# The first loads of a four-sequence transformer kernel: one rotation table, four early blocks on two queues, and two key masks shared by two engines

## The chip, the cores and the metric

The kernel runs on all 8 cores of one Trainium2 chip, each with 4 of the 32 sequences; the cores exchange nothing. The metric is device microseconds of the slowest core. A core has TensorE (PE) for matrix products, VectorE (DVE), ScalarE (ACT), GpSimd (POOL) and SyncE (SP). SP and ACT each issue DMAs into a queue of their own; in the profile SP's is q1 and ACT's is q10. Engines meet on semaphores, and each works through its own list strictly in order.

## The reference, cut to what matters

For x and ctx of shape (32, 128, 128):

```python
x = x + L0_xattn(layernorm(x), ctx, ctx)   # 16 heads of 8, rotation of q and k, softmax over all 128 keys
x = x + L0_ffn(layernorm(x))               # 8 experts, the best 2 weighted
x = x + L1_xattn(layernorm(x), ctx, ctx)   # the same with biases, window of 64 keys back
x = x + L1_ffn(layernorm(x))               # ternary weights, 8-bit activations, gelu

# inside L0_xattn
q, k, v = q @ Wq, k @ Wk, v @ Wv
qh, kh = rope(split(q)), rope(split(k))
score = einsum('bhqd,bhkd->bhqk', qh, kh) / sqrt(8)
out = softmax(score) @ vh
```

## The kernel before, in words

A unit u is one sequence in one attention layer: units 0 to 3 are the four sequences in layer 0, 4 to 7 the same in layer 1. Every engine has one list of steps, written out by hand (`keep_warm(10, "xn", 0); turn_xn(0); ...`), and that order is the schedule. Each step waits on the semaphores that it needs; `unseen` drops waits that are already known to be met.

The inputs come in ten packs, each one DMA of 128 rows, one for each partition. A pack holds several small tensors side by side, and its semaphore `loaded[p]` says that the whole of it has arrived. SP issues a, b, d, f, g, i in this order and then three biases, ACT issues c, e, h, j. Pack a has x of sequence 0 and an identity; b has ctx of sequence 0, the key weights and the keys' rotation table; c the query weights, the queries' rotation table (with 1/sqrt(8) in it) and the head mask `hmask`; d x and ctx of sequence 1; e x and ctx of sequences 2 and 3 and the value weights. The rest is for later: f small tensors and the output weights, g and h the experts' weights (1 MB each), i the last block's weights, j all of layer 1.

At the start, for unit 0: DVE takes the statistics of x (`norm_stats`, `norm_moments`), POOL forms 1/sqrt(var + eps) (`norm_eps`, `inverse_std`), DVE normalises, PE transposes (`turn_xn`), ACT copies it back (`xnT_out`), and PE multiplies it with the query weights (`project_q`). The key product (`project_k`) needs only ctx. DVE rotates both (`rotate_k`, `rotated_k`, `rotate_q`, `rotated_q`; the product by the table, then the sum of its halves). A row group of 32 partitions holds four heads; `K4[u]` (Kmasked in the profile) holds K four times, each time with three heads of each group zeroed by `hmask`, so that one product gives the scores of 4 heads (`scores`). The masks of units 0 and 1 are made by ACT in four instructions (`mask_keys_act`), those of the others by POOL in one (`mask_keys`). The maxima over the keys (`maxima`, nmax) are DVE's; they go back to PE, which forms transposed scores less their maximum (`scores_turned`, with Qmasked), ACT takes exponentials (P), and `weighted` multiplies them by V. Matrix products on a constant tile (`keep_warm`, tile warm) fill PE where it would wait in the first 14 us. V of layer 0 is zeroed by DVE (`zero_values`) and layer 1's by POOL (`constants(2)`, `constants(3)`); `constants(4)` then writes layer 0's columns of ones.

DVE's list at the start is: zero_values, norm_stats(0, 0), norm_moments(0, 0), normalise(0), rotate_k(0), rotated_k(0), rotate_q(0), norm_stats(0, 1), rotated_q(0), norm_moments(0, 1), rotate_k(1), norm_stats(0, 2), rotated_k(1), norm_stats(0, 3), norm_moments(0, 2), normalise(1), maxima(0, 0), ... Here norm_stats(0, 1) waits for pack d and norm_stats(0, 2) for pack e:

```python
if unseen(dve, loaded["adee"[s]], 16):
    dve.wait_ge(loaded["adee"[s]], 16)
```

Of the kernel before, what the change touches and what calls it, by code (L numbers as in the profile page):

```python
# [10 lines left out]
ALU = mybir.AluOpType  # L11
# [4 lines left out]
B_ALL, S, D = 32, 128, 128  # L16
B = B_ALL // NCORES
H = 16
DH = D // H
# [13 lines left out]
ROWS = 4  # L33
# [56 lines left out]
    "a": (("x0", D), ("ident", 128)),  # L90
    "b": (("ctx0", S), ("wk0", 2 * D), ("ropek0", 2 * 128)),
    "c": (("wq0", 2 * D), ("ropeq0", 2 * 128), ("hmask", PER_ROW), ("pick", PER_ROW)),
    "d": (("x1", D), ("ctx1", S), ("identb", 64)),
# [4 lines left out]
    "i": (("fw1", F), ("fw2", FC * D)),  # L98
    "j": (("wk1", 2 * D), ("wq1", 2 * D), ("wv1", D), ("rope1", 4 * 128), ("mask", ROWS * 2 * 64), ("bq", 2), ("bk", 2),
          ("bv", 1)),  # L100
# [4 lines left out]
def build(nc, t, out):  # L105
    ctx = ExitStack()
    with ctx:
# [20 lines left out]
        wq, wk, wv = [split("wq0", 2), split("wq1", 2)], [split("wk0", 2), split("wk1", 2)], [packed("wv0"), packed("wv1")]  # L128
        rope_q = [split("ropeq0", 2), split("rope1", 4)[:, 0:2, :]]
        rope_k = [split("ropek0", 2), split("rope1", 4)[:, 2:4, :]]  # L130
        ident, iota, hmask, picksmall, wg = (packed(name) for name in ("ident", "iota", "hmask", "pick", "wg"))
# [142 lines left out]
        k4_ready = sem("k4_ready")  # L274
        k4_on_act = sem("k4_on_act")
        v_ps = sem("v_ps")
        v_sb = sem("v_sb")
# [139 lines left out]
        @block.sync  # L417
        def _(sp):
            for p in "abdfgi":
                sp.dma_start(packs[p][:, :], t[f"pack_{p}"]).then_inc(loaded[p], 16)  # L420
            sp.dma_start(bo[:, :], t["bo"].broadcast_to([128, D])).then_inc(loaded_bo, 16)
            sp.dma_start(fb1[:, :], t["fb1"].broadcast_to([128, F])).then_inc(loaded_fbias, 16)
            sp.dma_start(fb2[:, :], t["fb2"].broadcast_to([128, D])).then_inc(loaded_fbias, 16)

            for s in range(B):
                sp.wait_ge(f_out, s + 1)
                sp.dma_start(out[:, s, :], yout[s][:, :]).then_inc(out_done, 16)
            sp.wait_ge(out_done, 16 * B)

        @block.gpsimd  # L430
        def _(pool):
# [10 lines left out]
            def constants(i):  # L442
                if i == 4:
                    if unseen(pool, v_zeroed, 1):
                        pool.wait_ge(v_zeroed, 1)
                if i == 5:
                    if unseen(pool, consts_set, ZEROS_SET):
                        pool.wait_ge(consts_set, ZEROS_SET)
                buffer, value = [(msplit[:, :, :].bitcast(F32), 0.0), (absmax[:, :, :], 1.0), (V[1][:, 0:2, :], 0.0), (V[1][:, 2:4, :], 0.0),
                                 (per_head[0][:, :, :, DH], 1.0), (per_head[1][:, :, :, DH], 1.0)][i]  # L450
                pool.memset(buffer, value).then_inc(consts_set, 1)
# [22 lines left out]
            def mask_keys(u):  # L474
# [4 lines left out]
                if unseen(pool, k_ready, run_of(L, s) + 1):  # L479
# [3 lines left out]
                                   ).then_inc(k4_ready, 1)  # L483

            def mask_queries(u):
                if unseen(pool, loaded["c"], 16):
                    pool.wait_ge(loaded["c"], 16)
                if unseen(pool, q_ready, u + 1):
                    pool.wait_ge(q_ready, u + 1)
                if unseen(pool, st_ps, PAIRS * (u - 3)):  # L490
                    pool.wait_ge(st_ps, PAIRS * (u - 3))
                pool.tensor_tensor(Q4[u % 4][:, :, :], Q[u][:, :].unsqueeze(1).broadcast_to([128, PER_ROW, 128]),  # L492
                                   hmask.unsqueeze(2).broadcast_to([128, PER_ROW, 128]), ALU.mult
                                   ).then_inc(q4_ready, 1)

            def rotate_k1(j):
                L, first, n = KEYS[j]
                if unseen(pool, k_biased, layer1_run(j) + 1):
                    pool.wait_ge(k_biased, layer1_run(j) + 1)
                pool.tensor_tensor(ktmp[j][:, :, :].rearrange("p a (b t) -> p a b t", b=n),  # L500
                                   kbias[j][:, :, :].rearrange("p a (b t) -> p a b t", b=n),
                                   rope_k[L].unsqueeze(2).broadcast_to([128, 2, n, 128]), ALU.mult
                                   ).then_inc(k_turning, 1)
# [78 lines left out]

            constants_small(); constants(0); constants(1); constants(2); constants(3); norm_eps(0, 0)
            inverse_std(0, 0); constants(4); norm_eps(0, 1); inverse_std(0, 1); norm_eps(0, 2); inverse_std(0, 2)
            spread_pick(); mask_queries(0); mask_queries(1); mask_keys(2); norm_eps(0, 3); mask_keys(3)
# [13 lines left out]
        def _(pe):  # L599
# [58 lines left out]
            def project_q(u):  # L658
                L, _ = sequence(u)
                if u == 0:  # L660
                    if unseen(pe, loaded["c"], 16):
                        pe.wait_ge(loaded["c"], 16)
                if L == 1:
# [28 lines left out]
            def scores(u):  # L692
# [4 lines left out]
                if u in KEYS_ON_ACT:  # L697
                    if unseen(pe, k4_on_act, KEYS_ON_ACT.index(u) + 1):
                        pe.wait_ge(k4_on_act, KEYS_ON_ACT.index(u) + 1)
                else:  # L700
# [238 lines left out]

            keep_warm(10, "xn", 0); turn_xn(0); keep_warm(8, "k", 0); project_k(0); project_q(0); keep_warm(6, "xn", 2); project_k(1)  # L940
            scores(0); keep_warm(3, "xn", 2); turn_xn(1); project_k(2); keep_warm(1, "xn", 2); turn_xn(2)
            project_q(1); project_v(0); project_q(2); turn_max(0); scores(1); scores_turned(0); scores(2)
# [26 lines left out]
        def _(act):  # L969
            def second_queue():  # L970
                for p in "cehj":
                    act.dma_start(packs[p][:, :], t[f"pack_{p}"]).then_inc(loaded[p], 16)
# [182 lines left out]
        def _(dve):  # L1155
            def zero_values():
                dve.memset(V[0][:, :, :], 0.0).then_inc(v_zeroed, 1)

# [38 lines left out]
            def rotate_k(j):  # L1197
                L, first, n = KEYS[j]
                if unseen(dve, k_ps, j + 1):
                    dve.wait_ge(k_ps, j + 1)  # L1200
                if unseen(dve, loaded["bj"[L]], 16):
                    dve.wait_ge(loaded["bj"[L]], 16)
                dve.tensor_tensor(ktmp[j][:, :, :].rearrange("p a (b t) -> p a b t", b=n),
                                  bank("k", j)[:, 0:2 * n * 128].rearrange("p (a b t) -> p a b t", a=2, b=n),
                                  rope_k[L].unsqueeze(2).broadcast_to([128, 2, n, 128]), ALU.mult
                                  ).then_inc(k_turning, 1)
# [8 lines left out]
            def rotate_q(u):  # L1215
# [7 lines left out]
                both = qbias[u % 2][:, :, :] if L else bank("q", u)[:, 0:256].rearrange("p (a t) -> p a t", a=2)  # L1223
                dve.tensor_tensor(qtmp[u % 2][:, :, :], both, rope_q[L], ALU.mult).then_inc(q_turning, 1)

# [251 lines left out]
def constants():  # L1477
# [15 lines left out]
    for L, f in enumerate(freqs):  # L1493
# [10 lines left out]
    out["hmask"] = ((p[:, None] // DH) % PER_ROW == np.arange(PER_ROW)[None, :]).astype(np.float32)  # L1504
    row = (p % 32)[:, None]
# [68 lines left out]
```

## Time and profile before

| | |
|---|---|
| median of 3 runs (lowest, highest) | 112.67 us (112.36, 113.62) |
| profiled execution, its own time | 111.53 us |
| its span on the slowest core, the others | 109.3 us, 108.3 to 109.3 us |
| busy share PE, DVE, ACT, POOL | 91%, 66%, 55%, 47% |
| data read by a core | 5.30 MB |
| chain that ended last | PE 47%, DVE 15%, issue 9%, ACT 9%, POOL 8%, DMA 8% |

The span runs from the first to the last instruction of a core; the profiled execution's own time is 2.2 us longer. PE is busy nearly all the time from 10 us on, but in the first 10 us part of that is `keep_warm`. The 8% of DMA in the chain are one piece at the start.

### The profile page before, as it was taken

The numbers are of one execution on the slowest core, as the hardware profiler recorded it, in microseconds if no ns is written. First come the engines' busy times: TensorE is split into PE (matmuls) and PEld (weight loads), VectorE is DVE, ScalarE is ACT, GpSimd is POOL, SyncE is SP. The second block draws the span as 40 slices with busy tenths as digits, with TensorE's granted clock in tenths as the row PEclk, the third lists the DMA queues.
The fourth block names the chain that finished last, engine by engine and source line by source line (L and its number), as shares of the span: only waits on it lengthen the run. The fifth ranks groups of instructions, "written<-read, shape, count | busy, mean of one in ns | idle before, by whom it ended". The sixth has DMA issues, their size and how long they took to land.

```text
span 109.3 us, 2921 instructions; the slowest of 8 cores (108.3 to 109.3 us)
## 1 busy us (share of the span) xinstructions
PE 99.7 (91%) x1104; PEld 69.7 (64%) x1104; DVE 72.0 (66%) x245; ACT 59.8 (55%) x149; POOL 51.2 (47%) x101
## 2 busy tenths in 40 slices
PE   6998995898999999999999999999889989799771
PEld 2264582474786889979999986595446537433440
DVE  5415999765962425529573868998975427999871
ACT  5004354465579483364466563281287388598970
POOL 8600768104704262968941448930999004362000
PEclk9999999999999999999999999999999999999997
DMA  3999999700000000000000000000000000000012
GB/s 59 196 248 315 297 325 301 191 19 6 0 0 0 6 3 3 0 6 0 0 0 0 0 6 0 0 3 6 0 0 6 0 6 0 0 3 0 0 30 72
DMA packets 2462, 5.75 MB, mean 53 GB/s; under 512 B 272, under 2 KB 1424, under 8 KB 2192
## 3 DMA queue, kind: packets, MB, share of 16 engines
q1 hardware_dynamic: 1872, 3.07, 9.9%
q10 hardware_dynamic: 576, 2.50, 8.1%
q8 instruction: 9, 0.15, 0.5%
q14 instruction: 5, 0.04, 0.1%
HBM read 5.30 MB, written 0.26 MB: 51 GB/s over the span
## 4 chain that ended last, share of the span: by engine, by line
PE 47%; DVE 15%; issue 9%; ACT 9%; POOL 8%; DMA 8%; SPq 1%; DVEq 0%; ACTq 0%; POOLq 0%
PE PS L869 12%; PE PS L884 11%; DMA pack_d<-in_pack_d 8%; DVE nmax L1235 6%; PE PS L721 4%; PE PS L780 4%; PE PS L753 3%; POOL Qmasked L492 3%; ACT hact L1113 2%; ACT P L1044 2%; PE PS L654 2%; POOL fw1q L539 1%; PE PS L855 1%; POOL fw2q L539 1%; DVE pack_e L1342 1%
## 5 line engine op out<-in xcount | busy, mean ns | idle before, releaser
L1235 DVE TENSOR_REDUCE nmax<-PS 128x8 f32<-128x1024 f32 x16 | 19.1, 1219 | 3.9 <-PE PS L721 3.8
L1085 ACT ACTIVATE hid<-PS,pack_f 128x128 f32<-128x128 f32 (+1 forms) x48 | 16.4, 401 | 8.7 <-PE PS L869 8.4
L1044 ACT ACTIVATE P<-PS 128x1024 f32<-128x1024 f32 x16 | 15.9, 1027 | 5.4 <-PE PS L761 5.4
L462 POOL TENSOR_SCALAR var_eps<-moments 128x1 f32<-128x1 f32 x16 | 3.6, 227 | 28.5 <-DVE moments L1175 28.4
L869 PE MATMUL PS<-xgT,pack_g 128*128 128x128 f32 (+1 forms) x96 | 16.7, 312 | 0.0
L884 PE MATMUL PS<-pack_h,hid 128*128 128x128 f32 x128 | 16.7, 276 | 0.0
L884 PEld LDWEIGHTS PS<-pack_h,hid 128*128 128x128 f32 x128 | 15.6, 192 | 0.2
L869 PEld LDWEIGHTS PS<-xgT,pack_g 128*128 128x128 f32 x96 | 13.8, 191 | 0.8
L721 PE MATMUL PS<-Kmasked,Q 32*128 32x512 f32 x64 | 9.1, 639 | 1.9 <-DVE nmax L1235 1.5
L608 PE MATMUL PS<-warm 128*128 128x512 bf16 x28 | 9.0, 469 | 1.0 <-POOL warm L435 1.0
L471 POOL TENSOR_TENSOR rstd<-var_eps,minus_half 128x1 f32<-128x1 f32 x16 | 9.0, 568 | 0.6
L753 PE MATMUL PS<-Qmasked,K 32*128 32x512 f32 x64 | 9.0, 632 | 0.1
L492 POOL TENSOR_TENSOR Qmasked<-Q,pack_c 128x512 f32<-128x512 f32 x8 | 8.2, 1040 | 1.0 <-DVE Q L1229 1.0
L780 PE MATMUL PS<-P,V 128*32 128x128 f32 x256 | 8.4, 276 | 0.0
L987 ACT COPY xnT<-PS 128x128 f32<-128x128 f32 x8 | 2.1, 261 | 9.3 <-PE PS L619 9.2
L780 PEld LDWEIGHTS PS<-P,V 128*32 128x32 f32 x256 | 6.4, 109 | 1.1 <-issue 0.3
L1342 DVE SCALAR_TENSOR_TENSOR pack_e<-PS,comb,pack_e 128x128 f32<-128x128 f32 x16 | 5.5, 346 | 2.1 <-PE PS L884 1.7
L608 PEld LDWEIGHTS PS<-warm 128*128 128x128 bf16 x28 | 3.0, 115 | 5.3 <-issue 3.0
L481 POOL TENSOR_TENSOR Kmasked<-K,pack_c 128x512 f32<-128x512 f32 x6 | 6.2, 1039 | 0.4 <-DVE K L1212 0.4
L500 POOL TENSOR_TENSOR ktmp<-kbias,pack_j 128x512 f32<-128x512 f32 x2 | 2.5, 1270 | 6.5 <-ACT kbias L1011 6.5
L1342 DVE SCALAR_TENSOR_TENSOR pack_a<-PS,comb,pack_a 128x128 f32<-128x128 f32 x8 | 2.7, 344 | 4.2 <-PE PS L884 4.0
L761 PEld LDWEIGHTS PS<-mT,pick 32*128 32x128 bf16 x128 | 2.8, 93 | 4.3 <-issue 4.3
(175 smaller groups left out, 192.3 us busy)
## 6 DMA issues: line engine op xcount, KB each, us to landing
pack_h<-in_pack_h ACTq DMA_DIRECT2D x1, 1024.0 KB, 12.0
pack_g<-in_pack_g SPq DMA_DIRECT2D x1, 1024.0 KB, 18.2
pack_j<-in_pack_j ACTq DMA_DIRECT2D x1, 834.5 KB, 18.1
pack_i<-in_pack_i SPq DMA_DIRECT2D x1, 512.0 KB, 18.4
pack_b<-in_pack_b SPq DMA_DIRECT2D x1, 320.0 KB, 6.0
pack_e<-in_pack_e ACTq DMA_DIRECT2D x1, 320.0 KB, 8.2
pack_c<-in_pack_c ACTq DMA_DIRECT2D x1, 260.0 KB, 4.9
fb<-in_fb SPq DMA_DIRECT2D x1, 256.0 KB, 16.7
```

The costliest lines, as they stand in the source:

```text
L471: pool.tensor_tensor(rstd[:, ln, s:s + 1], var_eps[:, ln, s:s + 1], minus_half[:, :], ALU.pow).then_inc(rstd_ready[ln], 1)
L492: pool.tensor_tensor(Q4[u % 4][:, :, :], Q[u][:, :].unsqueeze(1).broadcast_to([128, PER_ROW, 128]), hmask.unsqueeze(2).broadcast_to([128, ...
L608: pe.matmul(bank(*use)[:, 0:512], warm[:, :], warm[:, :].unsqueeze(1).broadcast_to([128, 4, 128]), start=True, stop=True)
L721: mm = pe.matmul(into[r], Q[u][row_group(r), :], K4[u][row_group(r), :, :], start=(L == 0), stop=True, skip_group_check=True)
L753: pe.matmul(into[r], K[L][row_group(r), s, :], Q4[u % 4][row_group(r), :, :], start=(L == 0), stop=False, skip_group_check=True)
L780: mm = pe.matmul(bank("o", u)[32 * i:32 * i + 32, 128 * p:128 * p + 128], V[L][:, s, first:first + 32], P[u % 4][:, h, :], start=(a == 0), ...
L869: mm = pe.matmul(bank("hid", g, e)[:, c * n * 128:(c + 1) * n * 128], w1[:, e, c * 128:(c + 1) * 128], xgT[g][:, :, :], start=True, stop=T ...
L884: mm = pe.matmul(bank("y", g, e)[:, b * 128:(b + 1) * 128], hid[expert(g, e) % HID_BUFFERS][:, c, b, :], w2[:, e, c, :], start=(c == 0), s ...
L1044: act.activation(P[u % 4][:, 8 * p:8 * p + 8, :], bank("turned", u, p).rearrange("p (h q) -> p h q", h=8), ACT.Exp).then_inc(exp_ready, 1)
L1085: act.activation(hid[expert(g, e) % HID_BUFFERS][:, c, 0:n, :], bank("hid", g, e)[:, c * n * 128:(c + 1) * n * 128].rearrange("p (b q) -> ...
L1235: dve.tensor_reduce(nmax[:, u, 8 * p:8 * p + 8], bank("max", u, p).rearrange("p (h k) -> p h k", h=8), AX.X, ALU.max, negate=True).then_in ...
L1342: dve.scalar_tensor_tensor(x, bank("y", g, e)[:, b * 128:(b + 1) * 128], comb[:, first + b, e:e + 1], x, ALU.mult, ALU.add).then_inc(m_y_a ...
```

## The change

The rotation tables of query and key become one (pack c), and the factor 1/sqrt(8) moves into `hmask`, which multiplies K in the scores and Q in the turned scores. With it pack j of layer 1 loses 256 of its 1669 columns. The query weights get a pack of their own, q. SP now issues a, c, d, e, f, g, i; ACT issues b and q ahead of its table load, then j and then h. In columns of 4 bytes, b goes from 640 to 384 and c from 520 to 264, q has 256; in KB, b is 192, c 132 and q 128.

Of the masks of units 0 and 1, ACT makes the first two copies and POOL the other two in one instruction (`mask_keys_half`), and PE waits for both. PE's list begins with six warm products, project_k(0), three warm ones, turn_xn(0), two, project_q(0), two, project_k(1), two, scores(0). DVE zeroes three quarters of V first, and the last quarter behind rotated_k(0); POOL's constants(3) goes behind inverse_std(0, 0).

```diff
-    "b": (("ctx0", S), ("wk0", 2 * D), ("ropek0", 2 * 128)),
-    "c": (("wq0", 2 * D), ("ropeq0", 2 * 128), ("hmask", PER_ROW), ("pick", PER_ROW)),
+    "b": (("ctx0", S), ("wk0", 2 * D)),
+    "c": (("rope0", 2 * 128), ("hmask", PER_ROW), ("pick", PER_ROW)),
+    "q": (("wq0", 2 * D),),
...
-    "j": (..., ("rope1", 4 * 128), ...
+    "j": (..., ("rope1", 2 * 128), ...
...
-            for p in "abdfgi":
+            for p in "acdefgi":
                 sp.dma_start(packs[p][:, :], t[f"pack_{p}"]).then_inc(loaded[p], 16)
...
-                    if unseen(pool, v_zeroed, 1):
-                        pool.wait_ge(v_zeroed, 1)
+                    if unseen(pool, v_zeroed, 2):
+                        pool.wait_ge(v_zeroed, 2)
...
+            def mask_keys_half(u):
+                L, s = sequence(u)
+                if unseen(pool, loaded["c"], 16):
+                    pool.wait_ge(loaded["c"], 16)
+                if unseen(pool, k_ready, run_of(L, s) + 1):
+                    pool.wait_ge(k_ready, run_of(L, s) + 1)
+                half = PER_ROW // 2
+                pool.tensor_tensor(K4[u][:, half:, :], K[L][:, s, :].unsqueeze(1).broadcast_to([128, half, 128]),
+                                   hmask[:, half:].unsqueeze(2).broadcast_to([128, half, 128]), ALU.mult
+                                   ).then_inc(k4_half, 1)
...
-            constants_small(); constants(0); constants(1); constants(2); constants(3); norm_eps(0, 0)
-            inverse_std(0, 0); constants(4); norm_eps(0, 1); inverse_std(0, 1); norm_eps(0, 2); inverse_std(0, 2)
+            constants_small(); constants(0); constants(1); constants(2); norm_eps(0, 0)
+            inverse_std(0, 0); constants(3); mask_keys_half(0); constants(4); norm_eps(0, 1); inverse_std(0, 1); mask_keys_half(1); norm_eps(0, 2); inverse_std(0, 2)
...
-            keep_warm(10, "xn", 0); turn_xn(0); keep_warm(8, "k", 0); project_k(0); project_q(0); keep_warm(6, "xn", 2); project_k(1)
-            scores(0); keep_warm(3, "xn", 2); turn_xn(1); project_k(2); keep_warm(1, "xn", 2); turn_xn(2)
+            keep_warm(6, "xn", 0); project_k(0); keep_warm(3, "xn", 0); turn_xn(0); keep_warm(2, "q", 0); project_q(0)
+            keep_warm(2, "xn", 2); project_k(1); keep_warm(2, "xn", 2); scores(0); keep_warm(3, "xn", 2); turn_xn(1); project_k(2); keep_warm(1, "xn", 2); turn_xn(2)
...
-                for i in range(PER_ROW):
+                for i in range(PER_ROW // 2):
                     mm = act.activation(K4[u][:, i, :], K[L][:, s, :], ACT.Copy, scale=hmask[:, i:i + 1])
...
-            first_table(); second_queue(); xnT_out(0); mask_keys_act(0); xnT_out(1); mask_keys_act(1); xnT_out(2)
+            second_queue("bq"); first_table(); second_queue("jh"); xnT_out(0); mask_keys_act(0); xnT_out(1); mask_keys_act(1); xnT_out(2)
...
-            zero_values(); norm_stats(0, 0); norm_moments(0, 0); normalise(0); rotate_k(0); rotated_k(0)
+            zero_values(0, 3); norm_stats(0, 0); norm_moments(0, 0); normalise(0); rotate_k(0); rotated_k(0); zero_values(3, 1)
...
-        q_scale = np.float32(DH ** -0.5)
-        tables = np.stack([cc * q_scale, ss * q_scale, cc, ss], 0)
+        tables = np.stack([cc, ss], 0)
...
-    out["hmask"] = (...).astype(np.float32)
+    out["hmask"] = (...).astype(np.float32) * np.float32(DH ** -0.5)
```

SP's list at the start of the program, before; each row is one DMA, with the partitions and the columns of 4 bytes that it fills:

```order
L420 DMA pack_a<-in_pack_a 128x256
L420 DMA pack_b<-in_pack_b 128x640
L420 DMA pack_d<-in_pack_d 128x320
L420 DMA pack_f<-in_pack_f 128x424
L420 DMA pack_g<-in_pack_g 128x2048
L420 DMA pack_i<-in_pack_i 128x1024
```

SP's list there now:

```order
L421 DMA pack_a<-in_pack_a 128x256
L421 DMA pack_c<-in_pack_c 128x264
L421 DMA pack_d<-in_pack_d 128x320
L421 DMA pack_e<-in_pack_e 128x640
L421 DMA pack_f<-in_pack_f 128x424
L421 DMA pack_g<-in_pack_g 128x2048
L421 DMA pack_i<-in_pack_i 128x1024
```

Pack e has come to SP as its fourth DMA, behind d. ACT's list at the start, before, down to its first masks:

```order
L977 ACT_TABLE_LOAD
L977 ACTIVATE first_exp<-first_exp 128x2 [waits consts_small]
L972 DMA pack_c<-in_pack_c 128x520
L972 DMA pack_e<-in_pack_e 128x640
L972 DMA pack_h<-in_pack_h 128x2048
L972 DMA pack_j<-in_pack_j 128x1669
L987 COPY xnT0<-PS 128x128 [waits xnT_ps]
L1003 ACTIVATE Kmasked0<-K0,pack_c 128x128 [waits k_ready,loaded_c]
L1003 ACTIVATE Kmasked0<-K0,pack_c 128x128 x3
```

ACT's list there now:

```order
L986 DMA pack_b<-in_pack_b 128x384
L986 DMA pack_q<-in_pack_q 128x256
L991 ACT_TABLE_LOAD
L991 ACTIVATE first_exp<-first_exp 128x2 [waits consts_small]
L986 DMA pack_j<-in_pack_j 128x1413
L986 DMA pack_h<-in_pack_h 128x2048
L1001 COPY xnT0<-PS 128x128 [waits xnT_ps]
L1017 ACTIVATE Kmasked0<-K0,pack_c 128x128 [waits k_ready,loaded_c]
L1017 ACTIVATE Kmasked0<-K0,pack_c 128x128
```

The third DMA of ACT's queue is now the wide pack j, the fourth the wide pack h. DVE's list from unit 0's rotation on, before:

```order
L1203 TENSOR_TENSOR ktmp0<-PS,pack_b 128x256 [waits loaded_b,k_ps]
L1212 TENSOR_TENSOR K0<-ktmp0 128x128 [waits k_turning]
L1224 TENSOR_TENSOR qtmp0<-PS,pack_c 128x256 [waits loaded_c,q_ps]
L1170 BN_STATS stats<-pack_d 128x6 [waits loaded_d]
L1229 TENSOR_TENSOR Q0<-qtmp0 128x128 [waits q_turning]
L1175 BN_AGGR moments<-stats 128x2 [waits stats_ready0]
L1203 TENSOR_TENSOR ktmp1<-PS,pack_b 128x256 [waits k_ps]
L1170 BN_STATS stats<-pack_e 128x6 [waits loaded_e]
L1212 TENSOR_TENSOR K0<-ktmp1 128x128 [waits k_turning]
```

DVE's list there now:

```order
L1217 TENSOR_TENSOR ktmp0<-PS,pack_c 128x256 [waits loaded_c,k_ps]
L1226 TENSOR_TENSOR K0<-ktmp0 128x128 [waits k_turning]
L1171 MEMSET V0 128x528
L1238 TENSOR_TENSOR qtmp0<-PS,pack_c 128x256 [waits q_ps]
L1184 BN_STATS stats<-pack_d 128x6 [waits loaded_d]
L1243 TENSOR_TENSOR Q0<-qtmp0 128x128 [waits q_turning]
L1189 BN_AGGR moments<-stats 128x2 [waits stats_ready0]
L1217 TENSOR_TENSOR ktmp1<-PS,pack_c 128x256 [waits k_ps]
L1184 BN_STATS stats<-pack_e 128x6 [waits loaded_e]
L1226 TENSOR_TENSOR K0<-ktmp1 128x128 [waits k_turning]
```

A quarter of the zeroing has come in, the key's table is now in pack c, and the statistics on packs d and e stand where they stood.

## Rows read from the trace of the kernel before

**Rows 1.** The chain that ended last, first 20 us: start, us, what.

```profile
1.64 8.40 DMA pack_d<-in_pack_d
...
16.96 2.30 DVE nmax L1235 x2
...
19.40 1.14 PE PS L721 x8
```

**Rows 2.** Timeline, first 14 us: start, us, engine, instruction, idle before and releaser.

```profile
0.72 1.28 ACT L977 ACT_TABLE_LOAD   x1 [0.72 <-PEq L1567]
...
0.73 0.38 SPq L420 DMA_DIRECT2D pack_a<-in_pack_a  x1
...
0.98 4.43 PE L608 MATMUL PS<-warm 128*128 128x512 bf16 x10 [0.98 <-POOL warm L435]
...
1.54 0.45 ACTq L972 DMA_DIRECT2D pack_e<-in_pack_e  x1
...
2.02 0.45 ACTq L972 DMA_DIRECT2D pack_h<-in_pack_h  x1
2.10 0.43 SPq L420 DMA_DIRECT2D pack_f<-in_pack_f  x1
...
5.54 1.89 PE L608 MATMUL PS<-warm 128*128 128x512 bf16 x8
...
8.76 1.28 ACT L1003 ACTIVATE Kmasked<-K,pack_c 128x128 f32<-128x128 f32 x4 [2.76 <-DVE K L1212]
10.06 0.29 DVE L1170 BATCH_NORM_STATS2 stats<-pack_d 128x6 f32<-128x128 f32 x1 [1.07 <-DMA pack_d<-in_pack_d]
...
10.27 0.28 DVE L1229 TENSOR_TENSOR Q<-qtmp 128x128 f32<-128x128 f32 x1
...
11.17 0.28 DVE L1170 BATCH_NORM_STATS2 stats<-pack_e 128x6 f32<-128x128 f32 x1
...
12.32 0.57 POOL L471 TENSOR_TENSOR rstd<-var_eps,minus_half 128x1 f32<-128x1 f32 x1
...
12.56 1.06 PE L654 MATMUL PS<-pack_e,pack_b 128*128 128x128 f32 x8
...
13.21 0.34 DVE L1180 TENSOR_SCALAR xn<-pack_e,moments,rstd 128x128 f32<-128x128 f32 x1
...
13.42 1.04 POOL L492 TENSOR_TENSOR Qmasked<-Q,pack_c 128x512 f32<-128x512 f32 x1
...
13.78 0.61 PE L671 MATMUL PS<-xnT,pack_c 128*128 128x128 f32 x4
```

**Rows 3.** DMA issues: KB, and us from issue to landing.

```profile
pack_h<-in_pack_h ACTq DMA_DIRECT2D x1, 1024.0 KB, 12.0
...
pack_e<-in_pack_e ACTq DMA_DIRECT2D x1, 320.0 KB, 8.2
...
pack_f<-in_pack_f SPq DMA_DIRECT2D x1, 212.0 KB, 12.1
```

**Rows 4.** DMA queues over 0 to 8.5 us: packets, MB, share of 16 engines.

```profile
q10 hardware_dynamic: 314, 0.83, 42.3%
q1 hardware_dynamic: 433, 0.63, 33.2%
```

**Rows 5.** The same over 0 to 12 us.

```profile
q10 hardware_dynamic: 427, 1.65, 53.2%
q1 hardware_dynamic: 557, 0.85, 29.0%
```

**Rows 6.** The same over 0 to 14 us.

```profile
q10 hardware_dynamic: 482, 1.98, 51.9%
q1 hardware_dynamic: 618, 1.18, 33.0%
```

**Rows 7.** The same over the span, and the granted clock in 40 slices (page).

```profile
PEclk9999999999999999999999999999999999999997
...
q10 hardware_dynamic: 576, 2.50, 8.1%
```

More of the change, by code:

```diff
@@ L98 @@
     "i": (("fw1", F), ("fw2", FC * D)),
-    "j": (("wk1", 2 * D), ("wq1", 2 * D), ("wv1", D), ("rope1", 4 * 128), ("mask", ROWS * 2 * 64), ("bq", 2), ("bk", 2),
+    "j": (("wk1", 2 * D), ("wq1", 2 * D), ("wv1", D), ("rope1", 2 * 128), ("mask", ROWS * 2 * 64), ("bq", 2), ("bk", 2),
           ("bv", 1)),
@@ L128, in build @@
         wq, wk, wv = [split("wq0", 2), split("wq1", 2)], [split("wk0", 2), split("wk1", 2)], [packed("wv0"), packed("wv1")]
-        rope_q = [split("ropeq0", 2), split("rope1", 4)[:, 0:2, :]]
-        rope_k = [split("ropek0", 2), split("rope1", 4)[:, 2:4, :]]
+        rope = [split("rope0", 2), split("rope1", 2)]
         ident, iota, hmask, picksmall, wg = (packed(name) for name in ("ident", "iota", "hmask", "pick", "wg"))
@@ L275, in build @@
         k4_on_act = sem("k4_on_act")
+        k4_half = sem("k4_half")
         v_ps = sem("v_ps")
@@ L501, in rotate_k1 @@
                                    kbias[j][:, :, :].rearrange("p a (b t) -> p a b t", b=n),
-                                   rope_k[L].unsqueeze(2).broadcast_to([128, 2, n, 128]), ALU.mult
+                                   rope[L].unsqueeze(2).broadcast_to([128, 2, n, 128]), ALU.mult
                                    ).then_inc(k_turning, 1)
@@ L660, in project_q @@
                 if u == 0:
-                    if unseen(pe, loaded["c"], 16):
-                        pe.wait_ge(loaded["c"], 16)
+                    if unseen(pe, loaded["q"], 16):
+                        pe.wait_ge(loaded["q"], 16)
                 if L == 1:
@@ L699, in scores @@
                         pe.wait_ge(k4_on_act, KEYS_ON_ACT.index(u) + 1)
+                    if unseen(pe, k4_half, KEYS_ON_ACT.index(u) + 1):
+                        pe.wait_ge(k4_half, KEYS_ON_ACT.index(u) + 1)
                 else:
@@ L969, in _, with second_queue @@
         def _(act):
-            def second_queue():
-                for p in "cehj":
+            def second_queue(those):
+                for p in those:
                     act.dma_start(packs[p][:, :], t[f"pack_{p}"]).then_inc(loaded[p], 16)
@@ L1155, in _, with zero_values @@
         def _(dve):
-            def zero_values():
-                dve.memset(V[0][:, :, :], 0.0).then_inc(v_zeroed, 1)
+            def zero_values(first, n):
+                dve.memset(V[0][:, first:first + n, :], 0.0).then_inc(v_zeroed, 1)
             def norm_stats(ln, s):
@@ L1200, in rotate_k @@
                     dve.wait_ge(k_ps, j + 1)
-                if unseen(dve, loaded["bj"[L]], 16):
-                    dve.wait_ge(loaded["bj"[L]], 16)
+                if unseen(dve, loaded["cj"[L]], 16):
+                    dve.wait_ge(loaded["cj"[L]], 16)
                 dve.tensor_tensor(ktmp[j][:, :, :].rearrange("p a (b t) -> p a b t", b=n),
                                   bank("k", j)[:, 0:2 * n * 128].rearrange("p (a b t) -> p a b t", a=2, b=n),
-                                  rope_k[L].unsqueeze(2).broadcast_to([128, 2, n, 128]), ALU.mult
+                                  rope[L].unsqueeze(2).broadcast_to([128, 2, n, 128]), ALU.mult
                                   ).then_inc(k_turning, 1)
@@ L1223, in rotate_q @@
                 both = qbias[u % 2][:, :, :] if L else bank("q", u)[:, 0:256].rearrange("p (a t) -> p a t", a=2)
-                dve.tensor_tensor(qtmp[u % 2][:, :, :], both, rope_q[L], ALU.mult).then_inc(q_turning, 1)
+                dve.tensor_tensor(qtmp[u % 2][:, :, :], both, rope[L], ALU.mult).then_inc(q_turning, 1)
             def rotated_q(u):
@@ L1503, in constants @@
     p = np.arange(128)
-    out["hmask"] = ((p[:, None] // DH) % PER_ROW == np.arange(PER_ROW)[None, :]).astype(np.float32)
+    out["hmask"] = ((p[:, None] // DH) % PER_ROW == np.arange(PER_ROW)[None, :]).astype(np.float32) * np.float32(DH ** -0.5)
     row = (p % 32)[:, None]
@@ L1545 @@
         "fw2": [a["L1_ffn_W2"].T.reshape(FC, 128, D).transpose(1, 0, 2)],
-        "ropeq0": [consts["rope"][:, 0, 0:2]], "ropek0": [consts["rope"][:, 0, 2:4]], "rope1": [consts["rope"][:, 1]],
+        "rope0": [consts["rope"][:, 0]], "rope1": [consts["rope"][:, 1]],
         **{name: [consts[name]] for name in ("ident", "identb", "mask", "hmask", "pick", "iota")},
```

## The prediction

> **What bounds the kernel now.** I read the chain of waits first, since the change touches the first 15 us alone. It begins with one transfer: pack d is issued at 1.64 and lands at 10.04 [rows 1]. Next the timeline. DVE stands idle for 1.07 us until d lands and takes its statistics at 10.06; only behind that comes the sum that finishes Q of unit 0 (10.27), though the mask of its keys was under way from 8.76 [rows 2]. So unit 0's own path has slack, and d sets the start. From there the chain is DVE's, nearly without a gap, to the maxima that end at 19.26, where PE takes over with the scores of unit 2 at 19.40 [rows 1]. Among DVE's first steps behind d is a second one that needs data: the statistics of sequence 2 out of pack e, at 11.17 [rows 2]. Pack e had been issued at 1.54 and landed 8.2 us later, at 9.74 [rows 2, 3], so it costs nothing now, with 1.43 us to spare. Everything that I count hangs on when d and e land, and so I went to the DMA queues last.
>
> **How the two queues share.** ACT's queue has 576 packets in all [rows 7] for four packs, so a pack is 144 packets whatever its width. From 8.5 to 14 us q1 moves 618 - 433 = 185 packets with 0.55 MB, and q10 482 - 314 = 168 with 1.15 MB [rows 4, 6]. The queues take turns packet by packet, and wide rows get more of the bandwidth. Pack f shows what that means for a narrow pack: 212 KB, issued at 2.10, landing at 14.20, together with the 1024 KB of pack h, issued at 2.02 and landing at 14.02 [rows 2, 3]. Both were in their queue's place behind d and e, and f went at h's pace.
>
> A pack lands later than the average engine has moved it. q1 had moved its first three packs (432 packets) at 8.5 [rows 4] and d landed at 10.04, 1.5 us later; 576 packets were reached at 12.6, between 557 at 12 and 618 at 14 [rows 5, 6], and f landed 1.6 later. I take 1.6.
>
> **The change, part by part. Pack e, the term that decides.** It moves from second on ACT's queue, beside b and d, to fourth on SP's, beside j and h. It is complete when q1 has moved 4 x 144 = 576 packets. By then q1 carries a, c, d, e = 740 KB = 0.76 MB. Now a and b are issued almost together, since SP issues a at 0.73 and ACT could start at 0.72, where its table load began [rows 2]; so q10 has no late start and keeps 168/185 = 0.91 of q1's pace or better: 525 to 576 packets, and I take 530. These are b, q and j whole (192 + 128 + 706.5 KB = 1.05 MB) and 98 of the 144 packets of h (0.71 MB). Together that is 1106 packets and 2.52 MB. Before, 2.48 to 2.50 MB had been moved at 12.0 (1.65 + 0.85) and 1100 packets at 14.0 [rows 5, 6]. By bytes alone the average is reached at 12.0, by packets alone at 14.1. As row width dominates there, I take 12.5, nearer to the bytes, and e lands at 12.5 + 1.6 = 14.1, against 9.74 now. The low bound: q10 stays 119 packets behind q1, as at 8.5 [rows 4]; 457 packets, 1.99 MB, reached by bytes at 10.3 (between rows 4 and 5), lands at 11.9. The high bound is by packets alone, 14.1 + 1.6 = 15.7.
>
> DVE then takes the statistics of sequence 2 at about 14.1 instead of 11.17: **+2.9 us**, bounds +0.7 and +4.5. DVE has no order in which it could pass this step: the sum for K of unit 1, the normalising of unit 1 and the maxima of unit 0 all stand behind it. From 11.17 to 19.26 its list is the same and was dense, so the whole row of work moves, and PE's scores of unit 2 with it. PE has its project_k(2) behind pack e too. I find nothing later that takes the shift back: the wait at 19.40 is on DVE's own maxima, and PE's chain follows directly from there.
>
> **Pack d** stays third on SP's queue, behind 260 KB instead of 448, but next to it q10 now carries b, q and most of j instead of c and e. With 432 + 400 packets and 0.43 + 0.87 = 1.30 MB the average is at 8.0 by bytes (1.46 MB at 8.5 [rows 4]) and at 9.8 by packets (747 at 8.5, 984 at 12 [rows 4, 5]). I take 8.3, so it lands at 9.9 instead of 10.04. Its bounds, 9.6 to 11.4, stay ahead of e in every case but the last; its worth is zero while e ends later.
>
> **The small packs.** b, c and q are moved when each queue has done two narrow packs, and land near 7. The first K and Q are then done before 9 us, about 1 us sooner than now, into a wait for d: 0. The extra two warm products between project_k(1) and scores(0) (2 x 1.89/8 = 0.47 us [rows 2]), the quarter of the zeroing on DVE and the earlier key product fall into that wait or into e's: 0.
>
> **The masks.** ACT's four took 1.28 us, two take 0.64 [rows 2]; POOL's instruction for all four copies has the size of Qmasked, 1.04 us, so the half is about 0.52. Unit 0's mask is done long before d. For unit 1 the half stands on POOL ahead of norm_eps(0, 2), which with the rstd behind it (0.57, ending at 12.89) feeds xn of sequence 2 at 13.21 [rows 2]; there are 0.3 us of slack. K of unit 1 is there some 0.4 us before norm_eps can start, so the half pushes it back by 0.1 to 0.2 us, inside the slack. Qmasked, at 13.42, slips by as much, and nothing on DVE reads it. Sum 0, bounds -0.1 and +0.3. The cover is DVE's maximum; without it the half would cost its 0.5.
>
> **The sum.** +2.9 + 0 + 0 = +2.9. The profiled execution's 111.53 (span 109.3 and 2.2 around it) becomes 114.4. The median of the runs is 112.67, 1.1 above the profiled one; the shift counts from there: 115.6, rounded to **115.5**.
>
> **Rivals.** (1) *The queues share by bytes.* Then e needs 740 KB on each queue, 1.52 MB, reached at 8.7, and lands at 10.3; d lands before 9, so DVE would get to e's statistics by then. The gain is 11.17 - 10.3 = 0.9 us, time 111.8; with a lag of 1.0 instead of 1.6 it is 1.5 us, time 111.2. This is the way in which the change gets faster: smaller blocks, all early. Against it: pack f would have landed near 11, not at 14.20, since equal bytes give it only 820 KB beside it.
>
> (2) *Turns of a whole pack, e ahead of h.* If each engine empties a pack's packets from one queue before it turns to the other, e comes behind j but before h: 740 + 1026.5 KB = 1.81 MB, reached at 9.7, landing at 11.3. That is +0.1, time 112.8. The landing of f together with h speaks against it here as well; the order of the first turn could differ, though, and with h first e would land as late as in my forecast.
>
> The Trainium skill, DMA: Bandwidth & Descriptors, "Queues, rings and completion order", says that an engine goes round-robin between the queues that have work, and that it drains a packet of some 9 to 17 descriptors before it switches. It speaks against this change in either reading: a small pack on the other queue is not served for its size. Taken literally, with 9 of this kernel's packets to an engine and pack, it gives rival 2, 112.8 against my 115.5; the landing of f agrees with the finer turns.
>
> (3) *PE cools.* e's delay leaves PE idle for some 2 us, from about 12 to 14, and there are 19 warm products instead of 28. The granted clock reads full in every slice but the last [rows 7], yet the first ten warm products take 4.43/10 = 0.44 us each and the next eight 0.24 [rows 2], so PE ran at 1.2 GHz before it ran at 2.4. If it falls back while e is awaited, the products behind e (1.06 + 0.61 us up to project_q(1) [rows 2]) take twice that before DVE can rotate Q of unit 1: +1.7 more, 117.2. Against it: PE sits idle for 1.46 us before 19.40, and that group takes 1.14 us there [rows 1] as elsewhere; the idle time here is longer by half.
> The Trainium skill, TensorE: Matmul & The Clock Gate, "HAM oscillation", describes just that, a wait for a transfer that throttles PE again. No row of before shows it.
>
> **How the numbers follow.** Forecast 0.66, of which 0.04 ends under +1.13 us (the low bound); rival 1 0.12, half of it over 1% faster; rival 2 0.10; rival 3 0.12. One per cent, 1.13 us, is about what can be told from no change. Faster 0.06, same 0.06 + 0.10 + 0.04 = 0.20, slower 0.74. The range starts at rival 2's 112.8, leaving rival 1 out, and ends at 117.6, above the forecast's high bound (112.67 + 4.5 = 117.2) and amid rival 3.
>
> **What would show it.** In the profile after: DVE's statistics on pack e wait for pack_e, 2 to 4 us, and the chain of waits begins with pack_e instead of pack_d; e lands near 14 beside h's packets; K of unit 0 is done before 8.5; PE is idle before turn_xn(1); the scores of unit 2 start near 22.3 instead of 19.40, and everything behind keeps that distance. If e lands before 11, the sharing was read wrongly and the kernel is not slower. If e lands at 14 and the end moves by less, something behind it had slack that I do not see.

## The result, and the profile after

The changed kernel takes 117.61 us (median of 4 runs, 116.66 to 117.81) against 112.52 us for the kernel before (112.18 to 113.62): ratio 1.0418, 95% interval 1.033 to 1.051, so 4.2% slower. The prediction said 115.5 us and slower, with a range up to 117.6, so that the measured time lies at the very end of it. The profiled execution took 117.81 us, with a span of 115.7 us on the slowest core, 7; the cores lie between 113.2 and 115.7, where they were between 108.3 and 109.3. Now and then an execution of any of these kernels shows a lower granted clock on cores of one die and takes some per cent longer; it is left out of the ratios.

The chain of waits of the kernel after, first 26 us (start, us, what), answers to [rows 1]:

```profile
2.10 12.47 DMA pack_e<-in_pack_e
14.57 0.02 issue
14.59 0.29 DVE stats L1184
...
15.90 0.47 PE PS L631
16.38 1.71 PE PS L666 x8
...
19.58 1.71 PE PS L697 x8
21.29 0.80 PE PS L683 x4
...
25.75 1.14 PE PS L735 x8
```

It begins with pack e instead of pack d. And from 15.90 to 22 it runs through PE, where before it ran through DVE. The scores of unit 2 start at 25.75 instead of 19.40, 6.35 us later, and the end of the span is 6.4 us later: all of it arises before 26 us, and nothing gives it back. The 6.4 us are the distance of the two slowest cores' spans; the medians of the runs are 5.1 us apart.

The timeline, with DVE's wait for the pack, the key products for sequences 2 and 3, and the two scores that follow (answering to [rows 2]):

```profile
9.71 0.29 DVE L1184 BATCH_NORM_STATS2 stats<-pack_d 128x6 f32<-128x128 f32 x1 [1.75 <-DMA pack_d<-in_pack_d]
...
14.59 0.29 DVE L1184 BATCH_NORM_STATS2 stats<-pack_e 128x6 f32<-128x128 f32 x1 [3.69 <-DMA pack_e<-in_pack_e]
...
15.90 0.47 PE L631 MATMUL PS<-pack_a,xn 128*128 128x128 f32 x1 [3.21 <-DVE xn L1194]
...
16.17 1.92 PE L666 MATMUL PS<-pack_e,pack_b 128*128 128x128 f32 x8
...
22.07 1.14 PE L735 MATMUL PS<-Kmasked,Q 32*128 32x512 f32 x8
```

DVE stands idle for 3.69 us. The eight products on pack e take 1.92 us; they took 1.06 in [rows 2]. The second score group comes at 22.07; before, it came at 15.72:

```profile
15.72 1.14 PE L721 MATMUL PS<-Kmasked,Q 32*128 32x512 f32 x8
```

The DMA issues (KB, us from issue to landing) and the queues over 0 to 12 us answer to [rows 3] and [rows 5]:

```profile
pack_h<-in_pack_h ACTq DMA_DIRECT2D x1, 1024.0 KB, 13.0
...
pack_j<-in_pack_j ACTq DMA_DIRECT2D x1, 706.5 KB, 8.9
...
pack_e<-in_pack_e SPq DMA_DIRECT2D x1, 320.0 KB, 12.5
...
pack_d<-in_pack_d SPq DMA_DIRECT2D x1, 160.0 KB, 8.0
```

```profile
q10 hardware_dynamic: 522, 1.78, 57.8%
q1 hardware_dynamic: 570, 0.76, 25.6%
```

The 320 KB of pack e took 12.5 us instead of 8.2 and land at 14.57, beside the 1024 KB of pack h, which was issued at 2.12 and lands at 15.12. At 12 us SP's queue has moved 570 packets, nearly the four packs a, c, d, e, and ACT's 522, the turns packet by packet of the forecast, with more than twice the bytes on ACT's side.

The clock has changed as well. The page's row for the granted clock, and the windows of core 7 (PE busy, the clock is the figure after POOL's):

```profile
PEclk9999965799999999999999999999999999999997
```

```profile
8.00:9.70 1.70, 0.00 (x0) 0.00 (x0) 0.00 (x0) 0.00 (x0) 0.00 (x0) 1.00 1.03 282
9.70:12.70 3.00, 2.97 (x17) 1.16 (x17) 1.00 (x4) 0.00 (x0) 0.78 (x2) 1.00 0.99 291
12.70:15.90 3.20, 0.00 (x0) 0.00 (x0) 1.31 (x6) 0.00 (x0) 0.75 (x2) 0.87 0.94 298
15.90:21.60 5.70, 5.70 (x26) 5.44 (x27) 3.93 (x9) 1.40 (x5) 3.22 (x5) 0.50 0.72 236
21.60:24.00 2.40, 2.40 (x28) 1.24 (x31) 1.71 (x4) 0.58 (x2) 1.04 (x2) 0.94 0.00 0
```

PE is idle for 3.2 us, the clock falls from 2.4 to 1.2 GHz, and 5.7 us of products behind pack e run at half speed. The granted clock is 0.50 over that stretch. All eight cores show such a stretch, between 12 and 22 us. It does not always begin in the wait for pack e: core 0 was idle for 1.85 us before pack d and is at half speed from 12 us on, while it works, whereas core 3 was idle for 2.10 us before pack d and kept the full clock until the wait for e.

### The profile page after: what moved, and what is told of

The parts are those of the page before. It is cut to its first block, busy times and chain, and to the rows that moved or that the text cites. A ratio compares the mean times of both kernels' runs of the same rounds, so it can differ in the third digit from the quotient of the medians.

```text
span 115.7 us, 2905 instructions; the slowest of 8 cores (113.2 to 115.7 us)
## 1 busy us (share of the span) xinstructions
PE 101.0 (87%) x1095; PEld 71.6 (62%) x1095; DVE 72.9 (63%) x246; ACT 58.8 (51%) x145; POOL 52.4 (45%) x103
## 4 chain that ended last, share of the span: by engine, by line
PE 50%; DVE 15%; DMA 11%; issue 9%; POOL 8%; ACT 4%; SPq 1%; DVEq 0%; POOLq 0%; ACTq 0%
PE PS L883 11%; PE PS L898 11%; DMA pack_e<-in_pack_e 11%; PE PS L735 5%; DVE nmax L1249 4%; PE PS L794 3%; PE PS L767 3%; POOL Qmasked L504 3%; PE PS L683 2%; PE PS L666 2%; PE PS L697 2%; ACT P L1058 2%; DVE absmax L1435 2%; POOL fw1q L551 1%; PE PS L869 1%
## 5 line engine op out<-in xcount | busy, mean ns | idle before, releaser
L620 PE MATMUL PS<-warm 128*128 128x512 bf16 x19 | 6.9, 477 | 1.0 <-POOL warm L436 1.0
L631 PE MATMUL PS<-pack_a,xn 128*128 128x128 f32 x8 | 2.5, 335 | 3.8 <-DVE xn L1194 3.7
## 6 DMA issues: line engine op xcount, KB each, us to landing
pack_e<-in_pack_e SPq DMA_DIRECT2D x1, 320.0 KB, 12.5
```

Source lines behind the costliest of these rows:

```text
L620: pe.matmul(bank(*use)[:, 0:512], warm[:, :], warm[:, :].unsqueeze(1).broadcast_to([128, 4, 128]), start=True, stop=True)
```

## The experiments

In each run the kernel before was run beside on the same chip, at 111.7 us in all of them, where it took 112.5 beside the changed kernel. The ratios are to the kernel before of the same run, and kernels of different runs are compared by their ratios.

**e1: pack e back on ACT's queue.**

```diff
-            for p in "acdefgi":
+            for p in "acdfgi":
...
-            second_queue("bq"); first_table(); second_queue("jh")
+            second_queue("bq"); first_table(); second_queue("ejh")
```

> The changed kernel with one thing undone: pack e goes back to ACT's queue, as its third transfer ahead of j and h; SP issues a, c, d, f, g, i. Late-e theory: e lands at 9.3 to 9.8, DVE takes its statistics at 10.0 to 10.5 instead of 14.59, PE has no idle time over 2 us, the clock stays full, and all of the loss is gone and 0.5 to 1 us more: 111.5 to 112.0 us. Rival, that the loss comes from the fewer warm products or the split masks: over 114 us, with e landing early and the clock still low. Packets in turns without regard to the width say that d comes a little sooner than in the changed kernel too.

Measured: 111.59 us, ratio 0.997 (0.994 to 1.001), by the ratios 5 us better than the change. The whole loss hangs on the place of this one transfer. Its DMA rows and the chain:

```profile
pack_e<-in_pack_e ACTq DMA_DIRECT2D x1, 320.0 KB, 6.0
...
pack_d<-in_pack_d SPq DMA_DIRECT2D x1, 160.0 KB, 5.8
```

```profile
0.72 3.51 DMA pack_b<-in_pack_b
...
4.28 1.22 PE PS L666 x4
5.50 1.28 PE PS L620 x3
```

On the profiled core d lands at 7.4 us and e at 7.7, and d is 2.6 us sooner than in [rows 1]; on the median core it is 1.4 us sooner (7.5 instead of 8.9). Pack e lands between 7.7 and 8.9 on all cores, sooner than the 9.3 to 9.8 that I expected. The time is in the expected range only because the kernel before was at 111.7 here; the gain of 0.5 to 1 us over it is not there. On the profiled core the chain has turned to PE: six warm products end at 3.7 us, pack b lands at 4.2, and the first key product and the warm ones behind it run at half speed (1.22 us for the four products that take 0.61 in other places; the profile's granted clock reads 1.00 there all the same, as in the first microseconds of every run here). Four of the cores start their first scores at 9.9 to 10.1, the others at 8.8 to 9.2, and the slow four set the time. So half of the cores were early, and the time is that of the others.

**e2: 16 warm products behind scores(0) in the changed kernel.**

```diff
-            ... scores(0); keep_warm(3, "xn", 2); turn_xn(1); ...
+            ... scores(0); keep_warm(16, "xn", 2); turn_xn(1); ...
```

> The changed kernel with 16 warm products instead of 3 behind scores(0), so that PE works on until about 15.8 while pack e is awaited. Two-part theory (late e +3.4, low clock +2.9): e lands as late as before (about 14.5), the granted clock stays full from 15 to 22, the second score group starts 3.4 to 3.6 us later than in the kernel before instead of 6.35, and the time is 115.6 to 116.2 us on the slowest core, about 1.5 to 3 us under the changed kernel. Rival, that the low clock costs nothing because DVE sets the pace: the time stays at 117.5. Rival, that the power limiter and not the idle time lowers the clock: the clock is low all the same.

Measured: 116.19 us, ratio 1.034 (1.026 to 1.043). The windows of core 6 and then of core 0:

```profile
8.00:10.00 2.00, 0.15 (x1) 0.15 (x2) 0.17 (x1) 0.00 (x0) 0.00 (x0) 1.00 0.97 282
10.00:12.00 2.00, 2.00 (x14) 0.80 (x14) 0.83 (x4) 0.00 (x0) 0.78 (x2) 0.87 1.05 346
12.00:14.00 2.00, 2.00 (x8) 0.58 (x5) 0.21 (x1) 0.00 (x0) 0.00 (x0) 0.50 0.93 295
```

```profile
8.00:10.00 2.00, 0.19 (x1) 0.00 (x0) 0.24 (x2) 0.00 (x0) 0.00 (x0) 1.00 0.98 295
10.00:12.00 2.00, 2.00 (x14) 0.95 (x14) 0.98 (x4) 0.00 (x0) 0.78 (x2) 1.00 1.10 317
12.00:14.00 2.00, 2.00 (x13) 0.90 (x10) 0.00 (x0) 0.00 (x0) 0.00 (x0) 1.00 0.87 304
```

Seven cores kept the full clock and had spans of 111.6 to 112.5 us. Core 6, idle for 2.02 us in the wait for pack d, fell to the lower clock behind it, was still at work on the slow warm products when pack e had landed, and took 114.0. Core 0 had been idle for 1.81 us and did not fall. The time lies at the end of the expected range, but by luck: core 6 set it, with a fall that I had not foreseen, and the theory is borne out by the seven other cores. The wait for d has to be filled too.

**e3: the kernel before with pack e as SP's fourth pack.**

```diff
-            for p in "abdfgi":
+            for p in "abdefgi":
...
-                for p in "cehj":
+                for p in "chj":
```

> The kernel before with one part of the change alone: pack e moved to SP's queue as its fourth pack of old width (a, b, d, e, f, g, i on SP; c, h, j on ACT). Late-e theory: e lands at 13.5 to 14.5, PE idles over 2.5 us before the transpose of unit 1, the clock falls there, and the time is 116 to 118 us, as in the changed kernel. If only the transfer counts and the clock stays full, 115 to 115.8 us. Rival, that e's place does not matter: 112.5 us.

Measured: 117.85 us, ratio 1.049 (1.041 to 1.057). The change of place of pack e alone, put into the old kernel with its 28 warm products and old masks, is as slow as the whole. In the chain, pack e, and the page's clock row:

```profile
2.10 14.14 DMA pack_e<-in_pack_e
```

```profile
PEclk9999955999999999999999999999999999999999
```

It landed at 16.24 on the slowest core, later than I expected. The wide pack h is now second on ACT's queue, and all that stands behind b on SP's queue was late: the statistics on d moved to 10.7 to 12.3 us (8.5 to 10.1 before), though what stands ahead of d on its own queue is the same. So the mix is another one than in the changed kernel: the statistics on e start at 15.5 us on the median core (14.2 there), and on three cores, which fell behind the wait for d, the clock is full again when PE reaches the products on pack e.

**e4: the kernel before with the split masks alone.** ACT makes two copies, `mask_keys_half` the others.

> The kernel before with the split masks alone: ACT makes two of the four copies of units 0 and 1, GpSimd the other two. My sum: nothing, 112.3 to 112.8 us, since unit 0's mask waits for Q anyway and GpSimd's half for unit 1 lies under a maximum of DVE. Rival, that the half on GpSimd delays the rstd of unit 2: up to +0.5 us. Rival, that ACT's free time lets the transpose copies start sooner: up to -0.3 us.

Measured: 111.92 us, ratio 1.001 (0.998 to 1.004): nothing that the times can tell, as in the sum. The traces tell a little more: DVE's normalising of unit 1 takes 0.57 us on every core instead of 0.32, while GpSimd works on its half of the mask.

**e5: PE kept at work in all three waits.**

```diff
-            keep_warm(6, "xn", 0); project_k(0); ...
-            keep_warm(2, "xn", 2); project_k(1); keep_warm(2, "xn", 2); scores(0); keep_warm(3, "xn", 2); ...
+            keep_warm(9, "xn", 0); project_k(0); ...
+            keep_warm(9, "xn", 2); project_k(1); keep_warm(2, "xn", 2); scores(0); keep_warm(14, "xn", 2); ...
```

> The changed kernel with PE kept at work through all three waits of the start: 9 warm products first instead of 6, 9 instead of 2 before project_k(1), where pack d is awaited, and 14 instead of 3 behind scores(0). In the run with 16 products behind scores(0) seven cores kept the full clock and started the second score group at 18.0 to 18.9, and one core, idle before pack d, fell to the lower clock at 11.5 and set the time. Two-part theory: here no core falls, all start it by 19.0, and the time is 114.5 to 115.2 us, which is what the late pack e alone costs (2.8 to 3.5 us). Rival, that the clock falls by itself at some moment and idle time has nothing to do with it: some core falls again and the time is 116 or more.

Measured: 114.81 us, ratio 1.027 (1.024 to 1.030). The page's clock row and pack e in the chain:

```profile
PEclk9999999999999999999999999999999999999998
```

```profile
2.10 12.28 DMA pack_e<-in_pack_e
```

The clock is full on all cores (0.997 or more). Pack e is still late: DVE's statistics on it start at 13.6 us on the median core and at 14.4 on the latest, where they start at 14.2 and 15.2 in the changed kernel and at 10.6 and 11.2 in the kernel before. The list of transfers is that of the changed kernel; e2 has the same list and 13.5 us, and so I take the 0.6 us as scatter.

The late pack alone, at full clock, costs 3.1 us, and the rest is the clock: 1.5% or 1.6 us by the ratios, whose intervals leave about 1% either way. The cores say it better. From the statistics on pack e to the second score group, a distance in which the landing has no part, it is 4.55 to 4.70 us in the kernel before, 4.8 on seven of the eight cores here (5.0 on the other), and 6.0 to 7.5 in the changed kernel: 1.5 us for the clock on the median core (6.27), 2.7 on the slowest (7.48). The slowest core's 6.35 us are therefore 3.4 for the landing, 2.7 for the clock and the other 0.3 for what is left, the split masks above all (see e10).

**e6: pack h ahead of pack j in the changed kernel** (`second_queue("hj")`).

> The changed kernel with pack h ahead of pack j on ACT's queue, so that the 8 KB rows of h run beside pack d. SP's queue is untouched. If the queues take turns by packets whatever their width, pack d, with about 0.3 MB more beside it, lands about 1 us later (9.5 to 11.5 us after the start on the median core instead of 8.1 to 10.3), and pack e, beside j as the fourth, lands within 0.7 us of where it did. If the queues share by bytes, neither moves.

Measured: 116.61 us, a single execution. DVE's statistics on pack d start at 10.2 us on the median core instead of 9.0, and those on pack e at 13.7 instead of 14.2. SP's queue is untouched, and d is 1.2 us later, which is more than the scatter of three kernels with the same transfers (the median core has pack d at 9.0 us in the changed kernel, 8.5 in e2, 8.2 in e5, 10.2 here): what runs beside a narrow pack sets its landing. The 0.5 us of pack e are within that scatter. Sharing by bytes would have moved neither.

**e7 and e8: the version of e1 with the start of PE mended.** e7 has `keep_warm(9, "xn", 0)` instead of 6; e8 leaves out `keep_warm(2, "xn", 2)` between project_k(1) and scores(0) as well.

> Pack e on ACT's queue ahead of j, and 9 warm products first instead of 6. With 6, PE stood idle from 3.6 until pack b landed and worked at half speed to about 9 on the slower cores, which started the first score group at 10.1, the others at 8.8. Theory: the blocks are early enough now and PE's slow start is the new bound; with 9 all cores run full speed from about 5.5, start the first scores at 8.3 to 8.9, and the time is 110.0 to 110.8 us, 1 to 1.5% under the kernel before. Rival, that pack d sets the start of the slower cores: no change from 111.6.

> As the one before, and without the two warm products between project_k(1) and scores(0). If DVE sets the pace behind pack e, the products cost nothing and the two kernels are within 0.3%; if scores(0) sets the pace now that e is early, 0.3 to 0.5 us less.

Measured: 110.70 us, ratio 0.991 (0.988 to 0.994), and 110.31 us, ratio 0.987 (0.986 to 0.989). In e7 all cores start the first scores at 9.1 to 9.8, the slow ones 0.3 us or more sooner than in e1, not at 8.3 to 8.9: unit 0's own path is in the chain there. In e8 they start at 8.8 to 9.3. The two products seem to cost 0.4 us and to be no longer hidden once both packs are early; the intervals of the two ratios touch, and so do those of e1 and e7.

e5 and e7 start alike, with 9 warm products, and e5 is 4.1 us slower. They differ in other warm products too, but these stand in waits in e5. So some 4 us is what the place of pack e costs once the rest of the start is mended: the 1.0 us that the rest gains in e7 is hidden behind a late pack.

**e9 and e10: e8 with GpSimd's zeroing back in its old place, then with the masks back on ACT as well.**

```diff
-            ... constants(2); norm_eps(0, 0)
-            inverse_std(0, 0); constants(3); mask_keys_half(0); ...
+            ... constants(2); constants(3); norm_eps(0, 0)
+            inverse_std(0, 0); mask_keys_half(0); ...
```

> The version with pack e on ACT's queue, 9 warm products and none before scores(0), and with GpSimd's second zeroing of V back ahead of norm_eps(0, 0), as in the kernel before. In every kernel that has it behind inverse_std(0, 0), DVE's normalising of unit 0 took 0.97 us instead of 0.35 and ended together with that zeroing. Theory: the two engines held each other up; DVE's step is back at 0.35, xn is there 0.6 us sooner, and where unit 0's own path sets the start (the cores whose pack d lands before 8) the first scores come up to 0.4 us sooner: 109.9 to 110.3 us. Rival, that the step is slow for another reason (the memory of pack a, DMA writes): it stays at 0.97.

> The same with the masks of units 0 and 1 made by ACT alone again, four instructions of 0.32. With an early start the cover of unit 0's mask (the wait for pack d) is thinner: K is done near 6.5, four copies end near 8.1, the scores begin near 8.8, so still 0: 0.1 us or less between this and the one before. Rival, that the split masks are what keeps the first scores early: 0.3 to 0.6 us slower than with the split.

Measured: 110.30 us, ratio 0.987 (0.985 to 0.989), and 110.01 us, ratio 0.985 (0.983 to 0.987). Timeline of the changed kernel and then of e9, from rstd to the normalising of unit 0:

```profile
4.86 0.98 POOL L452 MEMSET V<- 128x1056 f32 x1
...
4.95 0.97 DVE L1194 TENSOR_SCALAR xn<-pack_a,moments,rstd 128x128 f32<-128x128 f32 x1 [1.00 <-POOL rstd L472]
```

```profile
5.39 0.34 DVE L1194 TENSOR_SCALAR xn<-pack_a,moments,rstd 128x128 f32<-128x128 f32 x1 [1.00 <-POOL rstd L472]
```

The step is back at 0.34 or 0.35 us on every core (0.97 on every core of e8 too), but the time stays. On the profiled core pack d sets the start of scores(0) (DVE waits for it until 8.42). On the four cores where d had landed by 7.3 the first scores start at 8.4 to 9.1, and they start at 8.6 to 9.1 on the others. The mechanism was right and worth nothing here.

e10 is 1.5% faster than the kernel before and the fastest version. It is 0.2 to 0.3 us faster than e9, more than the 0.1 that I allowed. The ratios' intervals overlap, but all four executions (109.96 to 110.08 us) lie below the four of e9 that took 110.09 to 110.31 us (the fifth took 122.84 and is left out), and the traces show where it comes from. DVE's normalising of unit 1 in e9, with GpSimd's half of the mask beside it, and in e10:

```profile
10.08 0.61 POOL L493 TENSOR_TENSOR Kmasked<-K,pack_c 128x256 f32<-128x256 f32 x1
...
10.20 0.57 DVE L1194 TENSOR_SCALAR xn<-pack_d,moments,rstd 128x128 f32<-128x128 f32 x1
```

```profile
10.31 0.32 DVE L1192 TENSOR_SCALAR xn<-pack_d,moments,rstd 128x128 f32<-128x128 f32 x1
```

From the statistics on e to the second scores it is 4.8 to 4.9 us on all cores of e9 and 4.5 to 4.7 on all of e10. So the split masks are not free: they cost 0.2 to 0.3 us on this path.

## Why the prediction was right and where not

**Right: pack d bounds the start, and pack e takes its place.** The chain after begins with pack_e, the wait is 3.69 us (2 to 4 were named), and e1 and e3 show from both sides that this one transfer is necessary and sufficient for the loss.

**Right: packets in turns, whatever their width.** 530 packets on ACT's queue were forecast when SP has moved 576; 522 against 570 were there at 12 us. e6 and e3 moved pack d by 1.2 and about 2.5 us without touching what stands ahead of it on its queue. Rival 1, sharing by bytes, and rival 2, turns of a whole pack with e ahead of h, are out: both would have had e land by 11.3. The prediction left one way open for rival 2, with h first and e as late as in the forecast. The landings speak against it too: each engine would then finish h ahead of e and j ahead of d, but on all eight cores e lands before h, by 0.4 to 1.5 us, and d before j, by 0.3 to 2.9 us. The Trainium skill, DMA: Bandwidth & Descriptors, "Queues, rings and completion order", lets an engine drain a packet of some 9 to 17 descriptors before it switches, which would fit rival 2. Its rule that the queues alternate agrees with the trace (522 packets against 570); the landing at 14.57 instead of 11.3, ahead of h at 15.12, asks for finer turns.

**The size of that term.** +2.9 us were forecast. The statistics on e start 3.4 us later on the slowest core (14.59 instead of 11.17) and 3.6 on the median core; at full clock, in e5, the time is 3.1 us longer. The average engine was there near 12.1, as worked out (12.5); the last one came 2.4 us later instead of the 1.6 that I took from d and f.

**Wrong: "PE cools" was no rival of 0.12 but part of what happens.** The forecast of +2.9 us was for e alone at full clock, and e5, built to be that, gives +3.1. The changed kernel is that plus rival 3, which I put at 117.2, and 117.61 is nearest to that. That it lies within the range at all, at its very end, is luck as far as the forecast's sum goes: the sum had +2.9 us for the 5.1 measured, and the range had been drawn out to reach into rival 3.

Two steps failed. The first is the idle time: "some 2 us, from about 12 to 14" counts to the landing of e, but PE waits for the normalised x of unit 1, which DVE finishes 1.3 us behind the start of its statistics on e (14.59 to 15.90). With the forecast's own 14.1 that makes 2.7 us of idle time behind the warm products, which end at 12.7; it was 3.2. The second is the argument against a fall: 1.46 us of idle PE before 19.40 without a fall was taken as evidence that a wait half as long again would pass too. The wait was more than twice as long, and in e2 one core fell even behind 2.02 us. The cost was near the +1.7 given on the median core, 1.5 us, but 2.7 on the slowest, where v's products and project_q(2), not only those up to project_q(1), ran at half speed ahead of the second scores. The Trainium skill's page TensorE: Matmul & The Clock Gate, "HAM oscillation", describes a wait for a transfer that throttles PE, and slow products behind it; the traces of all eight cores agree, with a granted clock of 0.50.

**The terms put at zero.** Unit 0's K is ready early (6.26 instead of 8.66) and its mask soon after, into the wait for d, as said. The split masks: 1.001 in e4, but 0.2 to 0.3 us in e9 against e10. In e4 as well, the second scores stand 4.8 us behind the statistics on e instead of 4.55 to 4.70. The half on GpSimd took 0.61 us, not 0.52, and DVE's normalising of unit 1 beside it 0.57 us instead of 0.32, a neighbour that the sum did not look at. So the masks were mis-sized at zero, within the bound of +0.3. Pack d came 0.35 us sooner on the slowest core, within the bounds, and was worth nothing behind e. The zeroing behind inverse_std was put at zero without a look at its neighbour: it made DVE's normalising 0.97 us instead of 0.35, hidden in this kernel.

## What to carry to other kernels

When a narrow, urgent transfer is moved to another queue, count what will be beside it on the other queues as well as what is ahead of it on its own: here the wide packs j and h made 320 KB take 12.5 us. Keep all that the first microseconds need in the first places of both queues, and the wide packs behind them. A wait on the path can cost twice if it lets TensorE fall idle. Once it is mended, the next bounds may hide the gain until they too are mended: here the warm-up and two warm products (1.0% from e1 to e8), then the split masks (some 0.2%).

## What the runs showed of the hardware

- A DVE tensor_scalar from one tile to another took 0.97 us instead of 0.34 while GpSimd was zeroing memory, and both ended together (5.92 and 5.84 in the changed kernel); with the zeroing moved away it took 0.34 on all eight cores. The Trainium skill, SBUF — State Buffer, "Who interferes with whom", says that a tensor_scalar can use a two-port mode in which it and GpSimd exclude each other, the one that issued first holding the ports for its whole instruction. This agrees: the zeroing began first (4.86 against 4.95) and kept its length (0.98 us), and DVE is the one that waits.
- The fall of the clock differs from core to core under nearly the same idle time before pack d: in e2 core 6 fell behind 2.02 us and core 0 did not behind 1.81; in the changed kernel core 0 fell behind 1.85 us and core 3 did not behind 2.10. The slowest core sets the time, so it is enough that one falls.
- DVE's tensor_scalar took 0.57 us instead of 0.32 beside GpSimd's half of the masks, on all eight cores (e4 against the kernel before).
- Nine warm products ahead of the first key product, instead of six, brought the latest start of the first scores from 10.1 us to 9.8 and gave some 0.6% (ratio 0.997 to 0.991, intervals that touch).
